# Second attention on eight cores: maxima reduced two PSUM banks at a time, one exponential per head

**Profiler page.** One profiled execution on the slowest core, in us unless ns is written; L12 is line 12 of the kernel. 1 busy time (PEld: TensorE's weight loads), 2 busy tenths in 40 slices (PEclk: granted clock), 3 DMA queues, 4 the chain that ended last, 5 costly groups with the idle time before them and its releaser, 6 DMA issues. The chain is left out here.

```text
span 1474.0 us, 26520 instructions; the slowest of 8 cores (1467.3 to 1474.0 us)
## 1 busy us (share of the span) xinstructions
PE 1338.0 (91%) x10152; PEld 695.2 (47%) x10152; DVE 1043.9 (71%) x1912; ACT 931.9 (63%) x1444; POOL 215.6 (15%) x194
## 2 busy tenths in 40 slices
PE   3599639999999999999977599999999999989999
PEld 2455316666666666666645213333333333323444
DVE  5699746666766666766736597898898888833664
ACT  2499727777777777777734105666667666686552
POOL 4744322112112112112133000000000000000000
PEclk9799969999999999999989658999999999998999
DMA  9568597666766666665408850000000000000000
GB/s 234 222 196 237 174 207 170 155 161 146 172 142 160 157 156 151 154 159 143 114 10 191 202 134 1 6 1 6 2 5 7 1 18 17 1 6 28 6 6 12
DMA packets 136135, 150.12 MB, mean 102 GB/s; under 512 B 61920, under 2 KB 131496, under 8 KB 134600
## 3 DMA queue, kind: packets, MB, share of 16 engines
q1 hardware_dynamic: 135144, 147.64, 40.2%
q10 hardware_dynamic: 864, 0.77, 0.2%
HBM read 58.06 MB, written 31.31 MB: 61 GB/s over the span
## 5 line engine op out<-in xcount | busy, mean ns | idle before, releaser
L1663 DVE TENSOR_REDUCE maxima_of_parts<-max_ps 128x1 f32<-128x448 f32 x686 | 385.6, 617 | 49.1 <-PE max_ps L1548 42.2
L1686 ACT ACTIVATE weights<-s_ps 128x768 f32<-128x768 f32 (+1 forms) x400 | 308.6, 822 | 148.1 <-PE s_ps L1563 147.8
L1548 PE MATMUL max_ps<-k_stack,q_stack 96*128 96x448 bf16 (+1 forms) x728 | 240.8, 381 | 7.8 <-PEq L1176 7.4
L938 DVE CUSTOM_DVE_ANT_1 minus_logits<-logits_ps,bias_table 128x784 f32<-128x784 f32 x196 | 190.0, 970 | 33.0 <-PE logits_ps L817 32.9
L1563 PE MATMUL s_ps<-q_stack,k_stack 99*128 99x384 bf16 (+1 forms) x800 | 199.5, 335 | 6.7 <-ACT weights L1686 6.1
L1052 ACT ACTIVATE probs<-minus_logits,minus_max 128x784 f32<-128x784 f32 x196 | 185.2, 945 | 8.5 <-DVE minus_max L938 2.0
L1575 PE MATMUL sums_ps<-weights,values 128*32 128x384 f32 (+1 forms) x1600 | 175.7, 511 | 0.3 <-ACT weights L1686 0.3
L840 PE MATMUL turned_ps<-identity_w,probs 128*128 128x128 f32 x1176 | 169.1, 280 | 0.3 <-DVE probs_turned L706 0.3
L706 DVE COPY probs_turned<-turned_ps 128x512 f32<-128x512 f32 x196 | 115.6, 590 | 67.5 <-PE turned_ps L840 66.6
L840 PEld LDWEIGHTS turned_ps<-identity_w,probs 128*128 128x128 f32 x1176 | 128.8, 141 | 50.5 <-issue 43.0
L1548 PEld LDWEIGHTS max_ps<-k_stack,q_stack 96*128 96x128 bf16 (+1 forms) x728 | 66.9, 97 | 178.9 <-DVE maxima_of_parts L1663 133.4
(11 more groups left out here) (219 smaller groups left out, 1515.3 us busy)
## 6 DMA issues: line engine op xcount, KB each, us to landing
k_window_stack<-k_window_parts SPq DMA_DIRECT2D x294, 196.0 KB, 3.6
scratch_samples<-samples_sb SPq DMA_DIRECT2D x8, 2401.0 KB, 10.8
samp<-scratch_samples SPq DMA_DIRECT2D x49, 392.0 KB, 3.5
off_w_taps<-in_off_w_taps SPq DMA_DIRECT2D x14, 504.0 KB, 5.3
bias_table<-in_bias_table SPq DMA_DIRECT2D x1, 5408.0 KB, 40.2
q_window_stack<-scratch_qw_parts SPq DMA_DIRECT2D x42, 112.0 KB, 3.6
k_stack<-scratch_k_parts SPq DMA_DIRECT2D x42, 112.0 KB, 5.0
patch<-in_patches SPq DMA_DIRECT2D x4, 882.0 KB
```

Of the source, the lines that this page charges most:

```text
L938: dve.tensor_tensor_reduce(out=logit[:, g].rearrange("p (h r c) -> p h r c", h=2, c=RS), in0=wide_bank("logits", n, g)[:, :, 0:HS].rearran ...
L1548: last = pe.matmul(bank[size * place_of:size * place_of + size, 0:ROWT], qs[u][0:KD, j, first:first + size], ks[u][0:KD, j, keys], start=T ...
L1663: dve.tensor_reduce(most[:, half, i, kc:kc + 1], bank[:, 0:ROWT], AX.X, ALU.max).then_inc(max_out, 1)
L1686: act.activation(prob[:, k % RING, :, 0:width], sps[s % 2][:, :, 0:width], ACT.Exp, scale=float(HC ** -0.5)).then_inc(weights_ok, 1)
```

**Old kernel.**

| what | before |
|---|---|
| time, median of 3 runs | 1476.71 us |
| the profiled execution: its own time, its span | 1475.77 us, 1474.0 us |
| TensorE / VectorE / ScalarE busy over the span | 1338.0 / 1043.9 / 931.9 us |
| 840 to 850 us (only maxima of block 0): TensorE / VectorE / ScalarE busy, granted clock | 10.00 / 10.00 / 0.00 us of 10, 0.50 |
| 1050 to 1100 us (steady state): the same | 48.51 / 43.32 / 32.82 us of 50, 1.00 |
| 1310 to 1320 us (last block, no maxima left): the same | 9.77 / 0.56 / 8.09 us of 10, 1.00 |
| ScalarE's exponentials waiting for logits, 905 to 1290 us | 128.3 us in 161 waits |
| weight loads of the maxima waiting for VectorE, 905 to 1290 us | 94.4 us in 150 waits |

**Task.**

```python
x = x + _L0_conv_ref(_gn(x), ...)          # windowed attention with sampled keys
t = _to_tokens(x)
t = t + _L1_attn_ref(_ln_t(t), ...)        # the stage of the change
t = t + _L1_ffn_ref(_ln_t(t), ...)         # eight experts, two per token

def _L1_attn_ref(x, Wq, Wk, Wv, Wo, bo):
    q, k, v = (split(x @ Wq), split(x @ Wk), split(x @ Wv))
    sim = jnp.einsum('bhid,bhjd->bhij', q, k) * SCALE
    attn = jax.nn.softmax(sim, axis=-1)
    out = jnp.einsum('bhij,bhjd->bhid', attn, v)
    return out.transpose(0, 2, 1, 3).reshape(b, n, H * DH) @ Wo + bo
```

**Modification.** The PSUM of `attend` is divided anew. Maxima have two buffers of two banks, and one VectorE instruction reduces both banks (a "fill"; a turn and an odd last maximum take a fill of their own). Logits have three single banks instead of two pairs: each head has its own semaphore step and its own exponential, and the ring of weights holds 16 heads instead of 8 pairs, the same number of heads as before. TensorE's order changes too: a head's logits and then a share of the maxima, four times per key tile, and the sums of two key tiles one after the other at every second key tile, where before each tile's sums stood alone. The steps of `split` come one maximum later.

```diff
-        MAXBANKS = 3
-        RING = 8
+        MAXBANKS = 2
+        RING = 16
...
-                    if (g, half) > (0, 0) and n < SPLIT:
+                    if (g, half) > (0, 0) and 0 < n <= SPLIT:
                         before = (g, 0) if half else (g - 1, 1)
                         if before != (0, 1):
-                            steps.append(("split", *before, n))
-                            if n == SPLIT - 1:
+                            steps.append(("split", *before, n - 1))
+                            if n == SPLIT:
                                 steps.append(("turn", *before))
...
+        filled = [x for x in every if x[0] == "turn" or number(x) % 2 or is_last(x)]
+        fill_of = {x: i for i, x in enumerate(filled)}
...
-        prob = m.sb("weights", [C, RING, 2, WIDE])
+        prob = m.sb("weights", [C, RING, WIDE])
...
-        sps = [m.ps(f"s_ps{i}", [C, 2, 512]) for i in range(2)]
-        xps = [m.ps(f"max_ps{i}", [C, 512]) for i in range(MAXBANKS)]
+        SBANKS = 3
+        sps = [m.ps(f"s_ps{i}", [C, 512]) for i in range(SBANKS)]
+        xps = [m.ps(f"max_ps{i}", [C, 2, 512]) for i in range(MAXBANKS)]
...
-                    bank = xps[k % MAXBANKS]
-                    if k >= MAXBANKS:
-                        pe.wait_ge(max_out, k + 1 - MAXBANKS)
+                    fill = fill_number(every[k])
+                    bank = xps[fill % MAXBANKS][:, 0 if what == "turn" else number(every[k]) % 2]
+                    if fill >= MAXBANKS:
+                        pe.wait_ge(max_out, fill + 1 - MAXBANKS)
...
-                    if 2 * KT * g + s >= 2:
-                        pe.wait_ge(weights_ok, 2 * KT * g + s - 1)
-                    for i in range(2):
-                        j = 2 * pair + i
-                        last = pe.matmul(sps[s % 2][:, i, 0:width], ks[u][:, j, key_of(kt):key_of(kt) + C],
-                                         qs[u][:, j, first:first + width], start=True, stop=True)
-                    last.then_inc(s_mm, 1)
+                    kt, j = divmod(s, HG)
+                    k = HG * KT * g + s
+                    if kt == 0 and j % 2 == 0:
+
+
+                        pe.wait_ge(max_out, fill_of["turn", g, j // 2] + 1)
+                    if k >= SBANKS:
+                        pe.wait_ge(weights_ok, k - SBANKS + 1)
+                    pe.matmul(sps[k % SBANKS][:, 0:width], ks[u][:, j, key_of(kt):key_of(kt) + C],
+                              qs[u][:, j, first:first + width], start=True, stop=True).then_inc(s_mm, 1)
...
-                        for part, share in enumerate(((some + 2) // 3, (some + 1) // 3, some // 3)):
-                            if part < 2:
-                                logits(g, 2 * kt + part)
-                            else:
-                                sums(g, kt - 1)
-                            for _ in range(share):
+                        for j in range(HG):
+                            logits(g, HG * kt + j)
+                            for _ in range((some + HG - 1 - j) // HG):
                                 maxima(ahead)
                                 ahead += 1
+                        if kt % 2 == 0:
+                            sums(g, kt - 2)
+                            sums(g, kt - 1)
...
-                        i, kc = which
-                        dve.tensor_reduce(most[:, half, i, kc:kc + 1], bank[:, 0:ROWT], AX.X, ALU.max).then_inc(max_out, 1)
+                        last = number((what, g, half, *which))
+                        count = 1 + last % 2
+                        some = most[:, half].rearrange("p i k -> p (i k)")[:, last + 1 - count:last + 1]
+                        dve.tensor_reduce(some, bank[:, 0:count, 0:ROWT], AX.X, ALU.max).then_inc(max_out, 1)
...
-                        act.activation(prob[:, k % RING, :, 0:width], sps[s % 2][:, :, 0:width], ACT.Exp,
+                            act.wait_ge(sums_mm, (k - RING) // HG + 1)
+                        act.activation(prob[:, k % RING, 0:width], sps[k % SBANKS][:, 0:width], ACT.Exp,
                                        scale=float(HC ** -0.5)).then_inc(weights_ok, 1)
```

More of the change, by code:

```diff
@@ L1454, in attend, with number, is_last, fill_number @@
         place = {x: k for k, x in enumerate(every)}
+        def number(x):
+            return KCHUNKS * x[3] + x[4]
+        def is_last(x):
+            return number(x) == KCHUNKS * len(tiles_of(x[1])[x[2]]) - 1
+        filled = [x for x in every if x[0] == "turn" or number(x) % 2 or is_last(x)]
+        fill_of = {x: i for i, x in enumerate(filled)}
+        def fill_number(x):
+            if x in fill_of:
+                return fill_of[x]
+            return fill_of[(*x[:3], *divmod(number(x) + 1, KCHUNKS))]
         TILES = max(len(half) for g in range(NB) for half in tiles_of(g))
@@ L1549, in maxima @@
                                              ks[u][0:KD, j, keys], start=True, stop=True)
-                    last.then_inc(max_mm, 1)
+                    if every[k] in fill_of:
+                        last.then_inc(max_mm, 1)
                 def logits(g, s):
                     u, first, width = blocks[g]
-                    kt, pair = divmod(s, 2)
-                    if kt == 0:
-                        pe.wait_ge(max_out, place["turn", g, pair] + 1)
-                    if 2 * KT * g + s >= 2:
-                        pe.wait_ge(weights_ok, 2 * KT * g + s - 1)
-                    for i in range(2):
-                        j = 2 * pair + i
-                        last = pe.matmul(sps[s % 2][:, i, 0:width], ks[u][:, j, key_of(kt):key_of(kt) + C],
-                                         qs[u][:, j, first:first + width], start=True, stop=True)
-                    last.then_inc(s_mm, 1)
+                    kt, j = divmod(s, HG)
[6 more added lines that the diff above has]
+                              qs[u][:, j, first:first + width], start=True, stop=True).then_inc(s_mm, 1)
                 def sums(g, kt):
@@ L1572, in sums @@
                         pe.wait_ge(values_in[u], 2 * DMA)
-                    pe.wait_ge(weights_ok, 2 * KT * g + 2 * kt + 2)
+                    pe.wait_ge(weights_ok, HG * (KT * g + kt + 1))
                     for j in range(HG):
                         last = pe.matmul(ups[32 * j:32 * j + 32, 0:width], vs[u][:, kt, j],
-                                         prob[:, (2 * KT * g + 2 * kt + j // 2) % RING, j % 2, 0:width],
+                                         prob[:, (HG * (KT * g + kt) + j) % RING, 0:width],
                                          start=(kt == 0), stop=(kt == KT - 1))
@@ L1587, in _ @@
                 pe.wait_ge(kept.ones_set, 1)
-                for s in range(2):
+                for s in range(HG):
                     logits(0, s)
@@ L1598, in _ @@
                         some = min(max(soon, paced(g, kt) - paced(g, kt - 1)), len(every) - ahead)
-                        for part, share in enumerate(((some + 2) // 3, (some + 1) // 3, some // 3)):
-                            if part < 2:
-                                logits(g, 2 * kt + part)
-                            else:
-                                sums(g, kt - 1)
-                            for _ in range(share):
+                        for j in range(HG):
+                            logits(g, HG * kt + j)
+                            for _ in range((some + HG - 1 - j) // HG):
                                 maxima(ahead)
                                 ahead += 1
+                        if kt % 2 == 0:
+                            sums(g, kt - 2)
+                            sums(g, kt - 1)
                         if not follows and kt in GATE_STEPS:
-                            gates.on_tensor(pe, 0, GATE_STEPS[kt], xps[0])
+                            gates.on_tensor(pe, 0, GATE_STEPS[kt], xps[0][:, 0])
                     if follows:
                         logits(g + 1, 0)
+                        logits(g + 1, 1)
                     sums(g, KT - 1)
                     if follows:
-                        logits(g + 1, 1)
+                        logits(g + 1, 2)
+                        logits(g + 1, 3)
             @block.vector
@@ L1621, in split @@
                     if step == 0:
-                        dve.wait_ge(max_out, place["max", g, half, count - 1, KCHUNKS - 1] + 1)
+                        dve.wait_ge(max_out, fill_of["max", g, half, count - 1, KCHUNKS - 1] + 1)
                         last = dve.tensor_reduce(neg[mine], most[mine], AX.X, ALU.max, negate=True)
@@ L1655, in _ @@
                         continue
-                    k = place[what, g, half, *which]
-                    bank = xps[k % MAXBANKS]
-                    dve.wait_ge(max_mm, k + 1)
+                    fill = fill_of.get((what, g, half, *which))
+                    if fill is None:
+                        continue
+                    bank = xps[fill % MAXBANKS]
+                    dve.wait_ge(max_mm, fill + 1)
```

(26 more changed lines are left out.)

**Forecast.** TensorE was taken to bound the steady state, VectorE close behind. 175 tiles -16 us, start -7, turns +6, last block +4 gave about -13 us: 1463 us, range 1449 to 1481.

**Effect.** Change in run time: +5.3%.

The changed kernel took 1557.05 us (median of 4 runs, 1549.24 to 1652.08) against 1476.53 us; the ratio is 1.053, 95% interval 1.048 to 1.058. The forecast was 1463 us, so it missed by 94 us and in direction.

A forecast was written before the change was run, and what follows sets the result against it.

The forecast's parts named there:

- TensorE bounds the steady state, VectorE close behind: Second attention, steady state: TensorE busy 48.5 of 50 us, 2.41 us per key tile; VectorE's four maxima 2.48 us.
- A reduce of two banks takes 0.55 us per maximum instead of 0.62, which gives 7 us at the start: Before the first exponential, VectorE alone sets the pace: 84 maxima save 0.08 us each, 7 us.
- The shorter reduce ends VectorE's share in TensorE's waits: Steady state: two-bank reduces at 0.55 us per maximum, not 0.62, stop TensorE waiting for VectorE; no separate size.
- Sums of two key tiles together save 0.1 us per key tile: TensorE, sums: pairing halves about 0.2 us of exposed weight loading around the fp32 group, 0.1 us per key tile.
- An exponential of one head costs 0.50 us, and in the worst case ScalarE bounds the kernel at 1490 us: ScalarE: four heads 1.9 to 2.0 us instead of 1.6; at worst 2.45 us per tile; slower given 0.18.
- The last block loses 4 us to ScalarE: Last block, 25 tiles at 1.8 us without maxima: ScalarE becomes the bound, costing 4 us.
- Turns cost 6 us: Each of 14 turns waits for a 1.09 us maximum instead of 0.62: 6 us.
- The named danger: Exponentials over 0.5 us, starved through double sums, make ScalarE set 2.45 us per tile: 1490 us; slower given 0.18.

**Why the prediction was wrong.**

The main cause of the 77 us (1553.5 us, the median without the execution at 1652.1 us, against 1476.5 us) is the pair of two-bank buffers for maxima. With the same four banks used as single buffers, and everything else of the change kept, the kernel took 1497.2 us, and on cores with nearly the same granted clock seven of the attention's eight blocks took 421.4 us instead of 462.1 us; before the change it was 402.5 us. Two fills of two banks look like four banks, but a bank is given back only when its whole fill has been reduced (1.06 us), and a fill can be reduced only when both its halves are written. In steady state VectorE had four fills in 4.09 us and then nothing for 1.35 us while TensorE did the sums of two key tiles; TensorE waited for a buffer before the maxima that follow, and logits behind them waited with it. The pair of tiles took 5.43 us instead of 4.60. Where no fill straddled the sums, before the first turn, it was 5.15 us, and with four single buffers 4.56 us.

Nor did the longer reduce win anything. VectorE ahead of the first exponential, where it does nothing but reduce, in the kernel before and in the changed one (start us, us, count last):

```profile
847.53 5.92 DVE L1663 TENSOR_REDUCE maxima_of_parts<-max_ps 128x1 f32<-128x448 f32 x11
```

```profile
847.85 5.31 DVE L1688 TENSOR_REDUCE maxima_of_parts<-max_ps 128x2 f32<-128x896 f32 x5
```

Point by point:

- *TensorE bounds the steady state, VectorE close behind.* Right for the kernel before (TensorE 48.5 of 50 us busy, a key tile every 2.30 us, VectorE at work for 43.3 of 50 us). What it implied was missed: with two engines this close, anything that makes either wait for the other adds to the tile.
- *A reduce of two banks takes 0.55 us per maximum instead of 0.62, which gives 7 us at the start.* Wrong, and it was the step that hid the danger. The mean duration of 619 ns was read as VectorE's pace. Before the first exponential, the kernel before does eleven reduces in 5.92 us, 0.54 each, and the changed one five of two banks in 5.31 us, 1.06 each, 0.53 per maximum. From the first maximum to the first logits it was 49.5 us before (836.6 to 886.1 us; the maxima begin there, and not at about 829 us) and 49.6 us after (843.8 to 893.4 us): nothing was saved. The end of one instruction overlaps the start of the next. In the Trainium skill, "Perfetto Trace Analysis", section Optimizing Scalar/DVE Operations, the overhead as profiled is about twice what the engine is held, since the write acknowledgement overlaps the next instruction; these rows agree with the overlap: a reduce there lasts 602 ns, and the next one starts 532 ns behind its start ((5.92 - 0.60) / 10).
- *The shorter reduce ends VectorE's share in TensorE's waits.* It did not, and this is the step that failed: the sum had a term for the duration of a reduce and none for how long a bank is held or when a fill may start. TensorE's weight loads for maxima still waited 89.4 us for VectorE between 905 and 1350 us (94.4 us between 905 and 1290 us before), and VectorE's idle time before reduces went from 49.1 to 141.4 us. The Trainium skill, "PSUM — Partial Sum Buffer", section Engine vs sequencer instructions, says that matmuls start and complete in program order. The trace agrees: in the pair of tiles that took 5.43 us, three maxima started 0.43 to 0.63 us behind the matmul ahead of them instead of 0.17, and the logits behind them in the program came only after them.
- *Sums of two key tiles together save 0.1 us per key tile.* Mis-sized, and with a cost left out. Where nothing starved (four single banks for maxima), two tiles took 4.56 us instead of twice 2.31, which is 0.03 us per tile. Against that, 1.43 us of sums must be covered from PSUM. With three single banks for maxima (the kernel before with double sums alone) it cost 26 us (1502.9 us), with four single banks nothing (1497.2 and 1498.0 us). With two two-bank fills it cost 0.53 us per pair of tiles ahead of the first turn (5.15 us against twice 2.31), but behind it the single sums were no faster (twice 2.79 us against 5.43), and over seven blocks the difference is only 2 us (462.1 against 460.5 us).
- *An exponential of one head costs 0.50 us, and in the worst case ScalarE bounds the kernel at 1490 us.* The duration was right (507 ns), the use of it not. Fourteen ran in 5.53 us, 0.395 us each, and the kernel before with an exponential for each head and four banks took 1475.4 us, the same as with pairs. The named danger was the wrong engine. ScalarE did run out of logits at the double sums, as was forecast (1.65 us without work at each pair of tiles).
- *The last block loses 4 us to ScalarE.* The place was right, the size and cause off: 1.97 us per tile with three banks and single sums instead of 1.54 to 1.8 with four, about 10 us in all, and because three banks for four heads make TensorE wait before each tile's sums, not because of ScalarE's rate.
- *Turns cost 6 us.* Right in kind, too small. TensorE's idle time before turns was 11.5 us before and 24.6 us after. With four single banks for maxima and single sums it was still 19.0 us, so a longer reduce is only part of it.
- *Not in the forecast at all: the shift by turns.* With single sums and two-bank fills, key tiles with four maxima took 2.31 us before the first turn and 2.79 us behind it, where a fill began ahead of the sums and ended behind them. With turns kept out of the count of a tile's maxima, and that count made even, the tiles came back to 2.31 us and the kernel from 1542.3 to 1530.3 us, although TensorE's clock was lower (0.96 against 1.00 between 910 and 1290 us).

What stays open: the 21 us that are left with single banks are about 10 in the last block and 11 at turns and block ends. The new order of logits and maxima, the later split steps and the third bank were not separated there.

**What to carry to other kernels.**

Count PSUM buffers by what is handed over at once, not by banks: merging two banks into one instruction halves the number of buffers, and pays only if the reading engine has a gap between instructions to win. Check that gap by starts (eleven in 5.92 us), not by the mean duration. When one in-order engine feeds two others, ask for each stretch in which it feeds neither (here 1.43 us of sums) how much finished work each of them then has in front of it, and keep the hand-over units in step with that rhythm.

**What the runs showed of the hardware.**

TensorE's granted clock, at full speed in every 10 us window between 900 and 1320 us of the slowest core before, fell several times on the slowest core after. The windows of the changed kernel around a block's end (window, its length, busy us and count of TensorE, its weight loads, VectorE, ScalarE and GpSimd, then the granted clock):

```profile
950.00:955.00 5.00, 4.49 (x31) 1.68 (x32) 3.65 (x4) 2.88 (x7) 0.00 (x0) 1.00 0.02 5
955.00:960.00 5.00, 3.46 (x26) 1.11 (x24) 3.90 (x9) 2.51 (x6) 0.00 (x0) 1.00 0.00 0
960.00:965.00 5.00, 4.75 (x29) 1.69 (x29) 1.74 (x4) 1.96 (x4) 0.00 (x0) 0.66 0.00 0
965.00:970.00 5.00, 4.14 (x27) 1.13 (x23) 2.10 (x3) 4.06 (x11) 0.00 (x0) 1.00 0.10 25
```

TensorE waits for a turn in the second window (3.46 of 5 us busy), and in the third it is at 1.2 GHz for two thirds of the time (2 * (1 - 0.66)). It happened six times on core 0 from 950 to 1290 us, for 3.4 us or more each (a 10 us window at 0.83), and twice on core 3 in the same stretch. Core 0 took 471.0 us for the seven blocks and core 3 462.1 us, so such dips may explain 9 us of the slowest core's loss; no run took them away by themselves. The other cores fit: the mean granted clock over the seven blocks was highest on cores 3 and 4 (0.99 on core 3; 462.1 and 462.2 us), 0.97 on cores 1 and 2 (467.9 us both) and 0.96 on cores 0, 5 and 7 (470.8 to 471.0 us). Each of the six dips on core 0 began 0.2 to 1.2 us behind a turn for which TensorE had sat idle for 1.10 to 1.86 us; behind four more such turns (1.17 to 1.84 us idle) the clock stayed. In the kernel before, the longest idle time of TensorE in the same stretch was 1.07 us, and no dip came. The dips also go with the wider spread of this kernel, 1549 to 1561 us without the one at 1652 us, where the kernel before stays within 1475.3 to 1477.0 us.
